# Edge sum of a graph network: one of eight transfers of edge features issued by GpSimd instead of SyncE

## What was changed

SyncE sends the features of buffers 0 to 6 and loads seven numbers per turn. GpSimd sends those of buffer 7: after the subtraction of step 4 of a turn it waits until TensorE has finished with buffer 7 in the turn before, and issues the transfer, with the number that it has loaded anyway. The rest is unchanged.

```diff
@@ -401,6 +401,8 @@
+        ea = edge_attr.rearrange("(g p j) d -> g p (j d)", p=P, j=EG)
+        SWAP = 4
@@ -1254,6 +1256,11 @@   (GpSimd, inside the loop over h)
                                                     ALU.subtract).then_inc(e_rel[h], 1)
+                            if h == SWAP:
+                                pool.wait_ge(e_mm[EB - 1], i + 1)
+                                pool.dma_start(feats[:, EB - 1, :],
+                                               ea[bass.ds(grp[EB - 1], 1), :, :].rearrange("g p c -> (g p) c"))\
+                                    .then_inc(e_in[EB - 1], 16)
@@ -1515,11 +1522,10 @@   (SyncE)
-                    ea = edge_attr.rearrange("(g p j) d -> g p (j d)", p=P, j=EG)
                     with sp.Fori(0, ESTEPS // (EB * TURNS)) as i:
                         for turn in range(TURNS):
-                            grp = load(ENG.SP, i * (EB * TURNS) + turn * EB, EB, GROUPS - 1)
-                            for h in range(EB):
+                            grp = load(ENG.SP, i * (EB * TURNS) + turn * EB, EB - 1, GROUPS - 1)
+                            for h in range(EB - 1):
                                 sp.wait_ge(e_mm[h], i * TURNS + (turn + 1))
                                 sp.dma_start(feats[:, h, :], ea[bass.ds(grp[h], 1), :, :].rearrange("g p c -> (g p) c"))\
                                   .then_inc(e_in[h], 16)
```

## The computation

```python
agg  = segment_sum(x[src], dst, n)                   # layer 0, mean over in-edges
...
def _general_conv(x, edge_attr, src, dst, Wm, bm, We, be, Ws, bs):
    msg = x[src] @ Wm + bm + edge_attr @ We + be
    return segment_sum(msg, dst, num_segments=n) + x @ Ws + bs
h   = relu(_general_conv(x, edge_attr, ..., Wm1, ...))
out = _general_conv(h, edge_attr, ..., Wm2, ...)
```

## Where the time went without the edit

| | |
|---|---|
| time, median of 3 runs | 3695.16 us (3694.99 to 3695.51) |
| the profiled execution | 3708.37 us, span 3706.6 us |
| edge sum, first to last issue of a feature transfer | 1563.2 to 2115.2 us |
| chain that ended last, whole span | SPq L1524 7%, SPq L436 4% |
| 1600 to 2100 us: PE products L1138 | 6595, 432.4 us busy, 277 ns each |
| 1600 to 2100 us: ACT cast L1387 | 330, 401.8 us busy, 1263 ns each |
| 1600 to 2100 us: DVE marks L883 | 660, 319.4 us busy, 484 ns each |
| 1600 to 2100 us: DVE sums L894 | 659, 184.3 us busy, 280 ns each |
| 1600 to 2100 us: POOL subtraction L1251 | 658, 185.7 us busy, 304 ns each |
| feature transfer L1524, issue to landing | 2.9 us |

### Profiler output for the unedited kernel

One profiled execution on the slowest core, in us unless ns is written; L12 is line 12 of the kernel. 1 busy time (PEld: TensorE's weight loads), 2 busy tenths in 40 slices (PEclk: granted clock), 3 DMA queues, 4 the chain that ended last, 5 costly groups with the idle time before them and its releaser, 6 DMA issues.

```text
span 3706.6 us, 115627 instructions
## 1 busy us (share of the span) xinstructions
PE 3227.7 (87%) x39555; PEld 3003.5 (81%) x39555; DVE 2336.5 (63%) x5347; ACT 1645.3 (44%) x2155; POOL 2025.9 (55%) x2300
## 2 busy tenths in 40 slices
PE   0228999999999999688888888999999979999995
PEld 0227988888888888677777787999999879999995
DVE  7569998888888888588888754333333333333334
ACT  0132677878999999587888733000000210000000
POOL 7641234445666666333333216666666676667663
PEclk9869999999999999899999959999999999999997
DMA  2561445556666666577777628999999789999996
GB/s 91 101 63 42 166 192 212 218 199 237 255 233 257 231 258 234 190 215 214 217 217 216 185 57 289 402 403 402 402 402 402 288 312 402 402 403 402 402 402 224
DMA packets 321230, 967.63 MB, mean 261 GB/s; under 512 B 145402, under 2 KB 238594, under 8 KB 262238
## 3 DMA queue, kind: packets, MB, share of 16 engines
q1 hardware_dynamic: 274386, 893.02, 65.2%
q0 software_dynamic: 46784, 73.84, 6.9%
HBM read 700.07 MB, written 269.81 MB: 262 GB/s over the span
## 4 chain that ended last, share of the span: by engine, by line
PE 64%; SPq 11%; DVE 8%; issue 7%; POOL 5%; DMA 3%; DVEq 1%; ACT 0%; POOLq 0%; ACTq 0%
PE ps L1068 46%; PE ps L1091 11%; SPq L1524 7%; DVE union L770 5%; SPq L436 4%; PE ps L1060 3%; POOL abuf L1178 2%; PE ps L1028 1%; POOL union L1178 1%; PE ps L982 1%; PE ps L1147 1%; POOL acc L1166 0%; DMA abuf<-x_pad 0%; DMA early<-in_dst_dram 0%; DMA x_tab<-abuf 0%
## 5 line engine op out<-in xcount | busy, mean ns | idle before, releaser
L1231 POOL DMA_INDIRECT msg<-y_tab,idx x1368 | 1539.7, 1125 | 1030.9 <-ACT idx L1348 656.2
L1068 PE MATMUL ps<-union,abuf 128*128 128x192 bf16 x14896 | 1264.4, 247 | 14.0 <-DVEq L747 10.2
L1068 PEld LDWEIGHTS ps<-union,abuf 128*128 128x128 f16 x14896 | 1228.3, 98 | 18.8 <-issue 10.6
L1369 ACT ACTIVATE abuf<-ps 128x784 f16<-128x784 f32 x1216 | 1002.5, 824 | 236.0 <-PE ps L1091 209.2
L770 DVE TENSOR_TENSOR union<-lane,union 128x1568 f16<-128x1568 f16 (+3 forms) x1440 | 949.9, 710 | 31.2 <-PE ps L1091 27.9
L1068 PE MATMUL ps<-early,abuf 128*128 128x195 bf16 x7546 | 853.4, 249 | 0.0
L1068 PEld LDWEIGHTS ps<-early,abuf 128*128 128x128 f16 x7546 | 677.1, 99 | 100.9
L1091 PE MATMUL ps<-union 128*128 128x392 f16 (+2 forms) x4288 | 689.6, 288 | 51.2 <-DVE union L770 49.9
L1348 ACT ACTIVATE idx<-src_g 128x6 int32 (+1 forms) x228 | 46.4, 204 | 1279.0 <-PE ps L1060 1277.6
L1138 PE MATMUL ps<-union 128*64 128x128 f32 x7280 | 476.8, 278 | 83.8 <-DVE abuf L894 34.7
L1138 PEld LDWEIGHTS ps<-union 128*64 128x64 f32 x7280 | 413.6, 137 | 147.0 <-DVE abuf L894 119.1
(11 more groups left out here) (230 smaller groups left out, 1304.3 us busy)
## 6 DMA issues: line engine op xcount, KB each, us to landing
abuf<-a_dram SPq DMA_DIRECT2D x304, 1568.0 KB
a_dram<-abuf SPq DMA_DIRECT2D x76, 3136.0 KB
union<-in_edge_attr_dram SPq DMA_DIRECT2D x728, 160.0 KB, 2.9
msg<-y_tab,idx POOLq DMA_INDIRECT x1368
y_tab<-union SPq DMA_DIRECT2D x28, 336.0 KB, 3.0
y_tab<-early SPq DMA_DIRECT2D x7, 682.5 KB, 16.9
abuf<-x_pad SPq DMA_DIRECT2D x7, 448.0 KB, 6.0
abuf<-x_pad SPq DMA_DIRECT2D x14, 224.0 KB, 2.8
```

The source lines that it names most:

```text
L1068: last = nc.tensor.matmul(ps[:, bank, 0:3 * width_of[r]], abuf[:, buffer, hi * P:(hi + 1) * P], ycols[r][:, hi, :], start=hi == 0, stop=hi ...
L1231: pool.indirect_dma_start(msg[:, s, 0:3 * width_of[r]], None, y_tab[r], bass.IndirectOffsetOnAxis(ap=idx[:, s:s + 1], axis=0)).then_inc(ga ...
L1369: A.activation(abuf[:, j, :].rearrange("p (h w d) -> p w h d", w=WPB, d=WD) [:, w:w + 2, :, :], ps[:, w % 4:w % 4 + 2, 0:WIN].rearrange("p ...
```

## Expected

The prediction took SyncE's 6.1 us a turn to bound the edge sum, then GpSimd's transfer and wait for TensorE at about 6.3 us: 0.2 us x 91, some 20 us more, giving 3715 us, range 3650 to 3765.

## Timing with the edit

The kernel needs nearly the same time, 0.49% more.

The changed kernel takes 3714.25 us (median; 3706.64 to 3733.34), the kernel before, measured beside it, 3697.5 us (27 executions, one of them an outlier of 6118.91 us): ratio 1.0049, 95% interval 1.0034 to 1.0064, about 17 us slower.

The account below looks back on a forecast made before the run.

Parts of the forecast that it names:

- SyncE bounds the loop at 6.1 us a turn and is relieved by 0.52 us: Edge sum: SyncE's load and transfers take about 6.1 us a turn; the change removes one transfer, 0.52 us.
- VectorE's 5.6 us would come next: Edge sum: if nothing else bound, VectorE's about 5.6 us a turn would be next, about 45 us less.
- The transfer costs GpSimd about 1.4 us: Edge sum, GpSimd's turn: 4.7 us plus about 1.4 us for the transfer and 0.15 us for address registers: 6.3 us.
- GpSimd's wait for TensorE closes a loop of 6.2 to 6.5 us: Edge sum: GpSimd's in-order wait delays subtractions five to seven; turns of about 6.3 us, some 20 us more.
- At a transfer of 0.7 us or less the loop closes at 5.6 us: Edge sum, strongest way to the other side: cheap GpSimd transfer, time about 3650 us; faster was given 0.31.

## Afterwards

### Why the forecast had the right time for the wrong reason

**Main cause.** The change costs 17 us (ratio 1.0049) because the fold, 196 products behind the edge loop that add the two halves of the sums, usually runs at half TensorE clock: 40 us instead of 22 us, in both traces of the changed kernel, while the loop that was edited takes the same time. (The profile writes each fp32 product as two instructions; counts of products here are counts of instructions.) The cleanest pair of traces is the second of before and the first of the changed kernel, in which the next stage of TensorE ran alike: the spans differ by 18.2 us, the folds by 18.0 and the loops by 1.0. In the pair with the next stage at half clock in both (first of before, second of the changed kernel) the spans differ by 26.3 us, of which fold and loop are 19.1; the rest lies in stretches that the change does not touch. All traces, from the first to the last start of the products, in us (the next stage is the products with the layer's input weights that follow the fold; the seam is the stretch between the loop's last product and the fold's first; an extra product is one that nobody reads):

| kernel | span | edge loop | fold | next stage |
|---|---|---|---|---|
| before | 3706.6 | 550.6 | 21.9 | 60.0 |
| before, second trace | 3694.0 | 550.7 | 21.8 | 43.6 |
| changed | 3712.2 | 551.7 | 39.8 | 43.9 |
| changed, second trace | 3732.9 | 551.6 | 40.0 | 60.0 |
| changed, ten extra products at the seam | 3711.6 | 550.5 | 21.8 | 60.0 |
| changed, four extra products a turn | 3701.9 | 542.2 | 21.8 | 60.0 |
| changed, transfer behind subtraction 7 | 3667.9 | 510.8 | 21.8 | 60.0 |
| before, pause at the seam 1.94 us | 3709.4 | 550.7 | 21.8 | 60.0 |

Two stages can each meet half clock, for about 18 and 16 us. In its traces the kernel before met it in the second only or in neither, the changed one in the first only or in both. Neither is certain: one execution of the changed kernel took 3695.31 us, as before does with both at full clock, and two of before took 3730 and 3733 us, as the changed one does with both at half.

**What the engine did before the clock fell.** In the changed loop TensorE works in batches of 40 products with a pause after each: the last were 0.75, 0.73 and 0.19 us, then 1.33 us at the seam, and about 2 us into the fold the granted clock went from 1.00 to 0.50. The old loop paused too, less regularly (0.90, 0.44, 0.32 and 0.69 us at the end, then 1.10 us at the seam), and the clock stayed at 1.00. With ten products that nobody reads in the seam's pause, the fold ran at 275 ns a product again in the trace and the ratio to before was 1.0014 (0.9993 to 1.0036). With four in the pause of each turn the fold did so too and the ratio was 1.0008 (0.9986 to 1.003), but there the loop was also 9 us shorter, for a reason that is not shown, and the next stage ran at half clock, so that this time alone says little of the fold. The Trainium skill ("TensorE: Matmul & The Clock Gate", "What's actually happening") has two levels of the clock and says that "the default state is throttled, and activity releases the throttle". The trace agrees on two levels, 0.50 and 1.00, but not on the release: product followed product for 38 us of the fold, busy 10.00 of 10.00 us by the records, and the clock stayed at 0.50. Which pause decides stays open: the fold stayed at full clock with 1.94 us at the seam of the old loop, and with 1.34 us at the seam when the transfer stood behind the last subtraction, where TensorE pauses once a turn, for about 0.7 us (0.99 the last time). That pauses lower the clock at all is therefore argued from the two fillings and not shown.

**The forecast, step by step.**

- *SyncE bounds the loop at 6.1 us a turn and is relieved by 0.52 us.* Right. After the change it has left the chain of waits, and its load of seven numbers takes 1.45 us where that of eight took 1.65 us.
- *VectorE's 5.6 us would come next.* Right: with GpSimd's transfer moved behind the last subtraction the turn was 5.61 us, the loop 41 us shorter and the kernel at 3668.88 us (ratio 0.9909, 0.9876 to 0.9941).
- *The transfer costs GpSimd about 1.4 us, as the indirect one does beside a busy VectorE.* This step failed. It takes 0.55 us (553/553/602 ns), with VectorE busy for about 8 of every 10 us.
- *GpSimd's wait for TensorE closes a loop of 6.2 to 6.5 us, 0.2 us x 91 = 20 us more.* The loop is there, its size was off. It closes in 6.04 us: GpSimd's transfer and subtraction 5 (1808.35 to 1809.17), VectorE's marks (to 1809.69), the first of ScalarE's two casts that follow (to about 1810.96), 40 products (1811.21 to 1813.72), and 0.67 us until GpSimd moves again. Two errors offset each other in part: less its 1.4 us for the transfer, the forecast left 4.8 to 5.1 us for the rest, and the rest took 5.49 us. The old turn was 6.05 us, so the term measured about 1 us over 91 turns, not 20.
- *At a transfer of 0.7 us or less the loop closes at 5.6 us.* Also wrong, by the same short rest: at 0.55 us it closed at 6.04 us. The wait's place in GpSimd's order, not the transfer's price, ate the gain of about 40 us: with the same transfer, at the same 0.55 us, behind the last subtraction the loop took 510.8 us instead of 551.7.

So about 20 us were forecast in a loop that lost 1 us, and about 18 us arose in a stage that the forecast did not look at; that the two are alike is coincidence.

### What to carry to other kernels

Work that is moved to another engine brings its wait along; put it where nothing urgent stands behind it in that engine's order. Here the same transfer three subtractions later turned a loss of 0.5% into a gain of 0.9% (41 us of it in the loop; the fold was back at full clock in its trace, and the next stage at half). And when a loop's length is unchanged but the kernel is not, look at the granted clock of the stages behind the loop before believing in the loop.

### What was not expected of the hardware

- A plain transfer issued by GpSimd took 0.553 us of the engine, against 0.95 to 1.48 us for the indirect one of 128 rows, and its data landed 2.6 us after issue, as SyncE's did (2.6 us). The 91 transfers left the profile's hardware queue (q1: 274,386 packets before, 261,282 after, 144 a transfer) for its software queue (q0: 46,784 and 51,152, 48 a transfer). The Trainium skill ("DMA: Bandwidth & Descriptors", "SWDGE vs HWDGE vs iDMA") says that VectorE, while it runs in its 2-port mode, locks GpSimd out of the memory to which it writes its descriptors. No stretch of that kind shows here: 553 ns at the median and 602 at most, with VectorE busy for about 8 of every 10 us; whether VectorE ran in that mode here no run shows.
- TensorE's granted clock stayed at 0.50 through 38 us of fp32 products without a gap (2126 to 2164 us), and rose only in the next stage, at about 2170 us.
- The loop got shorter with four extra products a turn, and with TensorE's wait for the cast moved behind that for the sums: 542.2 us against 551.7 us. No run separates the two.
